# A fused audio tower: eight spread copies put on VectorE, and a new written-out order for all engines

## The diff under test

`keep_spread` for layer L1 goes from ScalarE's list to VectorE's (8 calls); for L0 it stays on ScalarE. Nothing else of the work changes hands. `JOB_ORDER` and the lists of TensorE, ScalarE, VectorE and GpSimd for the first three stages are replaced by new ones with the same calls in another order; SyncE's program and the loop over L1's experts are the same. The orders are long, so the diff shows the new function and, of each kind of list, a stretch.

```diff
+            def keep_spread(L, i):
+
+                wait(dve, L.mix_done, i)
+                wait_written(dve, L, (i, SPREAD))
+                b, _ = L.jobs[i, SPREAD]
+                dve.tensor_copy(inv_rows[:, :, :], job_bank[b][:, :].rearrange("p (c n) -> p c n", c=DC)).then_inc(job_free[b], 1)
...
 # TensorE, in L1's attention
-            turn_probs(L1, 2, 1, 1); turn_probs(L1, 2, 1, 2); turn_probs(L1, 2, 1, 3); turn_normed(L1, 4); project_v(L1, 3)
-            turn_inverse(L1, 2); values(L1, 2, 1); scores(L1, 3, 1); project_qk(L1, 4, 1); spread_inverse(L1, 2); turn_ffn_in(L1, 1)
-            project_qk(L1, 4, 0); turn_probs(L1, 3, 0, 0); turn_probs(L1, 3, 0, 1); turn_probs(L1, 3, 0, 2); turn_probs(L1, 3, 0, 3)
-            route(L1, 1); project_out(L1, 2); scores(L1, 4, 0); values(L1, 3, 0); turn_probs(L1, 3, 1, 0); turn_probs(L1, 3, 1, 1)
+            turn_probs(L1, 2, 1, 0); turn_probs(L1, 2, 1, 1); turn_probs(L1, 2, 1, 2); turn_probs(L1, 2, 1, 3); project_v(L1, 3)
+            turn_inverse(L1, 2); turn_normed(L1, 4); values(L1, 2, 1); scores(L1, 3, 1); spread_inverse(L1, 2); project_qk(L1, 4, 1)
+            project_qk(L1, 4, 0); turn_ffn_in(L1, 1); turn_probs(L1, 3, 0, 0); turn_probs(L1, 3, 0, 1); turn_probs(L1, 3, 0, 2)
+            route(L1, 1); scores(L1, 4, 0); turn_probs(L1, 3, 0, 3); project_out(L1, 2); values(L1, 3, 0); turn_probs(L1, 3, 1, 0)
...
 # ScalarE, in L1's attention
-            keep_turned(L1, 0, 1, 2); exponentials(L1, 1, 0, 0); keep_normedT(L1, 2); exponentials(L1, 1, 0, 1); keep_v(L1, 1)
-            exponentials(L1, 1, 0, 2); shared_silu(7, 2); keep_inverse(L1, 0); exponentials(L1, 1, 0, 3); keep_q(L1, 2)
-            keep_spread(L1, 0); keep_turned(L1, 1, 0, 0); keep_turned(L1, 1, 0, 1); exponentials(L1, 1, 1, 0)
```

More of the change, by code:

```diff
@@ L966, in _ @@
-            values(L0, 2, 1); turn_inverse(L0, 2); turn_normed(L0, 4); project_v(L0, 3); scores(L0, 3, 1); spread_inverse(L0, 2)
-            project_qk(L0, 4, 1); project_qk(L0, 4, 0); turn_probs(L0, 3, 0, 0); turn_probs(L0, 3, 0, 1); turn_probs(L0, 3, 0, 2)
-            turn_probs(L0, 3, 0, 3); scores(L0, 4, 0); count(L0, 0); project_out(L0, 2); conv(6, 1); turn_probs(L0, 3, 1, 0)
-            values(L0, 3, 0); turn_probs(L0, 3, 1, 1); turn_ffn_in(L0, 1); turn_probs(L0, 3, 1, 2); turn_probs(L0, 3, 1, 3)
@@ L980, in _ @@
-            spread_inverse(L0, 5); turn_probs(L0, 6, 0, 0); turn_probs(L0, 6, 0, 1); turn_probs(L0, 6, 0, 2)
-            turn_probs(L0, 6, 0, 3); turn_ffn_in(L0, 4); count(L0, 3); scores(L0, 7, 0); values(L0, 6, 0); turn_probs(L0, 6, 1, 0)
-            turn_probs(L0, 6, 1, 1); project_out(L0, 5); turn_probs(L0, 6, 1, 2); turn_probs(L0, 6, 1, 3); scores(L0, 7, 1)
-            turn_inverse(L0, 6); route(L0, 4); turn_probs(L0, 7, 0, 0); values(L0, 6, 1); spread_inverse(L0, 6)
-            shared_gate_up(0, 0); project_v(L0, 7); count(L0, 4); shared_gate_up(0, 1); turn_ffn_in(L0, 5); project_out(L0, 6)
@@ L989, in _ @@
-            count(L0, 6); route(L0, 7); shared_gate_up(2, 0); shared_gate_up(2, 1); shared_gate_up(2, 2); count(L0, 7)
+            conv(0, 0); conv(0, 1); conv(1, 1); conv(1, 0); turn_normed(L0, 0); project_qk(L0, 0, 0); project_qk(L0, 0, 1)
+            project_v(L0, 0); scores(L0, 0, 0); conv(2, 1); conv(2, 0); turn_normed(L0, 1); turn_probs(L0, 0, 0, 0)
+            turn_probs(L0, 0, 0, 1); project_qk(L0, 1, 0); scores(L0, 0, 1); project_qk(L0, 1, 1); conv(3, 1); conv(3, 0)
+            turn_probs(L0, 0, 0, 2); turn_probs(L0, 0, 0, 3); scores(L0, 1, 0); turn_probs(L0, 0, 1, 0); values(L0, 0, 0)
@@ new lines, in _ @@
+            turn_probs(L0, 0, 1, 1); turn_probs(L0, 0, 1, 2); turn_probs(L0, 0, 1, 3); turn_normed(L0, 2); project_v(L0, 1)
+            values(L0, 0, 1); scores(L0, 1, 1); turn_probs(L0, 1, 0, 0); turn_inverse(L0, 0); project_qk(L0, 2, 1)
+            project_qk(L0, 2, 0); spread_inverse(L0, 0); turn_probs(L0, 1, 0, 1); conv(4, 0); turn_probs(L0, 1, 0, 2)
+            turn_probs(L0, 1, 0, 3); conv(4, 1); scores(L0, 2, 0); values(L0, 1, 0); turn_probs(L0, 1, 1, 0)
+            turn_probs(L0, 1, 1, 1); turn_probs(L0, 1, 1, 2); project_out(L0, 0); turn_probs(L0, 1, 1, 3); project_v(L0, 2)
@@ new lines, in _ @@
+            turn_inverse(L0, 1); values(L0, 1, 1); scores(L0, 2, 1); turn_normed(L0, 3); spread_inverse(L0, 1)
+            turn_probs(L0, 2, 0, 0); project_qk(L0, 3, 0); turn_probs(L0, 2, 0, 1); turn_probs(L0, 2, 0, 2); conv(5, 0)
+            project_qk(L0, 3, 1); turn_probs(L0, 2, 0, 3); project_out(L0, 1); values(L0, 2, 0); scores(L0, 3, 0)
+            turn_ffn_in(L0, 0); turn_probs(L0, 2, 1, 0); turn_probs(L0, 2, 1, 1); conv(5, 1); turn_probs(L0, 2, 1, 2); route(L0, 0)
+            turn_probs(L0, 2, 1, 3); turn_inverse(L0, 2); scores(L0, 3, 1); values(L0, 2, 1); project_v(L0, 3)
@@ new lines, in _ @@
+            spread_inverse(L0, 2); turn_ffn_in(L0, 1); turn_probs(L0, 3, 0, 0); turn_probs(L0, 3, 0, 1); turn_normed(L0, 4)
+            conv(6, 0); project_qk(L0, 4, 1); project_out(L0, 2); project_qk(L0, 4, 0); count(L0, 0); conv(6, 1); route(L0, 1)
+            turn_probs(L0, 3, 0, 2); turn_probs(L0, 3, 0, 3); turn_probs(L0, 3, 1, 0); scores(L0, 4, 0); values(L0, 3, 0)
+            turn_probs(L0, 3, 1, 1); turn_probs(L0, 3, 1, 2); turn_probs(L0, 3, 1, 3); project_v(L0, 4); turn_inverse(L0, 3)
@@ new lines, in _ @@
+            turn_normed(L0, 5); values(L0, 3, 1); scores(L0, 4, 1); turn_probs(L0, 4, 0, 0); turn_probs(L0, 4, 0, 1); conv(7, 1)
+            conv(7, 0); spread_inverse(L0, 3); project_qk(L0, 5, 0); turn_probs(L0, 4, 0, 2); turn_probs(L0, 4, 0, 3)
+            project_qk(L0, 5, 1); count(L0, 1); turn_ffn_in(L0, 2); values(L0, 4, 0); scores(L0, 5, 0); turn_probs(L0, 4, 1, 0)
+            turn_probs(L0, 4, 1, 1); turn_probs(L0, 4, 1, 2); turn_probs(L0, 4, 1, 3); route(L0, 2); project_v(L0, 5)
+            turn_inverse(L0, 4); values(L0, 4, 1); scores(L0, 5, 1); project_out(L0, 3); turn_normed(L0, 6); turn_probs(L0, 5, 0, 0)
@@ new lines, in _ @@
+            spread_inverse(L0, 4); turn_probs(L0, 5, 0, 1); project_qk(L0, 6, 1); turn_probs(L0, 5, 0, 2); project_qk(L0, 6, 0)
+            turn_probs(L0, 5, 0, 3); project_out(L0, 4); count(L0, 2); scores(L0, 6, 0); values(L0, 5, 0); turn_probs(L0, 5, 1, 0)
+            turn_probs(L0, 5, 1, 1); turn_probs(L0, 5, 1, 2); turn_probs(L0, 5, 1, 3); turn_ffn_in(L0, 3); project_v(L0, 6)
+            route(L0, 3); values(L0, 5, 1); turn_normed(L0, 7); scores(L0, 6, 1); turn_inverse(L0, 5); turn_probs(L0, 6, 0, 0)
@@ new lines, in _ @@
+            project_qk(L0, 7, 1); project_qk(L0, 7, 0); spread_inverse(L0, 5); turn_probs(L0, 6, 0, 1); turn_probs(L0, 6, 0, 2)
+            turn_probs(L0, 6, 0, 3); count(L0, 3); scores(L0, 7, 0); project_out(L0, 5); values(L0, 6, 0); turn_ffn_in(L0, 4)
+            turn_probs(L0, 6, 1, 0); turn_probs(L0, 6, 1, 1); turn_probs(L0, 6, 1, 2); route(L0, 4); turn_probs(L0, 6, 1, 3)
+            shared_gate_up(0, 0); turn_inverse(L0, 6); scores(L0, 7, 1); values(L0, 6, 1); turn_probs(L0, 7, 0, 0)
+            turn_probs(L0, 7, 0, 1); spread_inverse(L0, 6); turn_probs(L0, 7, 0, 2); shared_gate_up(0, 1); project_v(L0, 7)
@@ new lines, in _ @@
+            project_out(L0, 6); turn_probs(L0, 7, 0, 3); turn_ffn_in(L0, 5); count(L0, 4); shared_gate_up(0, 2); route(L0, 5)
+            values(L0, 7, 0); turn_probs(L0, 7, 1, 0); turn_probs(L0, 7, 1, 1); turn_inverse(L0, 7); turn_ffn_in(L0, 6)
+            turn_probs(L0, 7, 1, 2); turn_probs(L0, 7, 1, 3); spread_inverse(L0, 7); count(L0, 5); route(L0, 6); values(L0, 7, 1)
+            shared_gate_up(1, 0); project_out(L0, 7); shared_down(0); count(L0, 6); shared_gate_up(1, 1); turn_ffn_in(L0, 7)
@@ L1017, in _ @@
-            turn_probs(L1, 1, 1, 1); turn_probs(L1, 1, 1, 2); turn_probs(L1, 1, 1, 3); turn_ffn_in(L1, 0); turn_inverse(L1, 1)
-            scores(L1, 2, 1); route(L1, 0); values(L1, 1, 1); spread_inverse(L1, 1); project_v(L1, 2); turn_normed(L1, 3)
-            turn_probs(L1, 2, 0, 0); turn_probs(L1, 2, 0, 1); turn_probs(L1, 2, 0, 2); turn_probs(L1, 2, 0, 3); project_qk(L1, 3, 0)
-            project_out(L1, 1); project_qk(L1, 3, 1); count(L1, 0); values(L1, 2, 0); turn_probs(L1, 2, 1, 0); scores(L1, 3, 0)
@@ L1025, in _ @@
-            turn_probs(L1, 3, 1, 2); turn_probs(L1, 3, 1, 3); turn_normed(L1, 5); project_v(L1, 4); values(L1, 3, 1)
-            turn_inverse(L1, 3); scores(L1, 4, 1); count(L1, 1); spread_inverse(L1, 3); project_qk(L1, 5, 0)
-            turn_probs(L1, 4, 0, 0); turn_probs(L1, 4, 0, 1); turn_probs(L1, 4, 0, 2); turn_ffn_in(L1, 2); turn_probs(L1, 4, 0, 3)
+            turn_probs(L1, 0, 1, 1); turn_probs(L1, 0, 1, 2); turn_probs(L1, 0, 1, 3); project_v(L1, 1); turn_normed(L1, 2)
+            turn_inverse(L1, 0); values(L1, 0, 1); scores(L1, 1, 1); turn_probs(L1, 1, 0, 0); turn_probs(L1, 1, 0, 1)
@@ new lines, in _ @@
+            shared_gate_up(7, 2); spread_inverse(L1, 0); project_qk(L1, 2, 0); turn_probs(L1, 1, 0, 2); project_out(L1, 0)
```

(96 more changed lines are left out.)

509 lines of the change are left out of this document (204 added, 305 removed).

## What the kernel has to compute

```python
h = _L0_tok_ref(x, ...)                                   # einsum, mean of two, LayerNorm
h = h + _L0_attn_ref(_layernorm(h), Wq, Wk, Wv, Wo)
h = h + _L0_ffn_ref(_layernorm(h), router, 16 experts, shared)
h = h + _L1_attn_ref(_layernorm(h), w_qkv, w_out)
h = h + _L1_ffn_ref(_layernorm(h), gate, 64 experts)
# attention, per head:
scores = einsum('bqhd,bkhd->bhqk', q, k) / scale
attn = softmax(where(causal, scores, NEG_INF))
out = einsum('bhqk,bkhd->bqhd', attn, v)
```

## The kernel as it stood

| | us |
|---|---|
| median of three runs | 1126.71 |
| the profiled execution, its own time | 1126.23 |
| its span in the profile | 1124.4 |
| PE busy | 1056.8 (94%) |
| PEld busy | 888.2 (79%) |
| ACT busy | 525.7 (47%) |
| DVE busy | 486.9 (43%) |
| POOL busy | 323.1 (29%) |

### Profiler output for the unedited kernel

The page is one execution under the profiler, slowest core; times in us unless marked ns, Lnnn a source line. Parts: engine busy times, 40 slices in busy tenths (PEclk is TensorE's granted clock), DMA queues, the critical chain, the costliest instruction groups (busy, mean ns, idle before and its releaser), DMA issues.

```text
span 1124.4 us, 23451 instructions
## 1 busy us (share of the span) xinstructions
PE 1056.8 (94%) x7376; PEld 888.2 (79%) x7376; DVE 486.9 (43%) x2589; ACT 525.7 (47%) x1904; POOL 323.1 (29%) x319
## 2 busy tenths in 40 slices
PE   5999998899999999899998199999999999999996
PEld 4888876776666668677776199999999999999995
DVE  3678998722322223568988422222222222222221
ACT  0899999521112111999998033232333332323331
POOL 4231542423343433003235612121222222121222
PEclk8999999999999999999999689999999999999998
DMA  9922010155566634029111199999999898999980
GB/s 328 376 97 104 21 35 26 49 162 135 129 165 158 161 79 99 1 100 388 36 33 40 31 349 310 315 313 314 316 318 317 308 312 305 312 315 322 320 283 10
DMA packets 152005, 219.03 MB, mean 195 GB/s; under 512 B 15423, under 2 KB 124438, under 8 KB 151409
## 3 DMA queue, kind: packets, MB, share of 16 engines
q1 hardware_dynamic: 132976, 203.41, 52.4%
q0 software_dynamic: 18944, 14.62, 7.2%
HBM read 184.74 MB, written 43.09 MB: 203 GB/s over the span
## 4 chain that ended last, share of the span: by engine, by line
PE 80%; ACT 9%; DVE 4%; issue 3%; POOL 2%; DMA 1%; POOLq 0%; SPq 0%; DVEq 0%; ACTq 0%
PE bank L1070 21%; PE bank L1083 19%; PE bank L940 9%; ACT probs L1146 6%; PE bank L950 6%; PE bank L795 4%; PE bank L827 3%; PE bank L908 3%; PE bank L776 2%; PE bank L818 2%; PE bank L917 2%; PE bank L841 2%; PE bank L804 2%; PE bank L926 1%; PE bank L868 1%
## 5 line engine op out<-in xcount | busy, mean ns | idle before, releaser
L1313 ACT ACTIVATE dhidT<-bank,b1T 128x128 f32<-128x128 f32 x512 | 145.9, 368 | 308.7 <-PE bank L1070 308.7
L1070 PE MATMUL bank<-probsT,arena 128*128 128x128 f32 x2048 | 241.1, 276 | 0.1
L1070 PEld LDWEIGHTS bank<-probsT,arena 128*128 128x128 f32 x2048 | 235.7, 193 | 0.5 <-DVE probsT L1719 0.5
L1083 PE MATMUL bank<-arena,dhidT 128*128 128x256 f32 x1024 | 231.5, 379 | 0.0
L1083 PEld LDWEIGHTS bank<-arena,dhidT 128*128 128x128 f32 x1024 | 189.8, 190 | 23.1
L748 POOL DMA_INDIRECT out<-probsT,slot_token x64 | 98.6, 1540 | 376.0 <-DMA out<-probsT,slot_token 304.5
L1146 ACT ACTIVATE probs<-probs,neg_max 128x128 f32<-128x128 f32 x512 | 197.6, 393 | 1.6 <-DVE neg_max L1405 1.4
L1737 DVE TENSOR_TENSOR probsT<-bank,b_wide 128x256 f32<-128x256 f32 x64 | 27.2, 425 | 346.4 <-PE bank L1083 346.4
L1405 DVE CUSTOM_DVE_ANT_0 probs<-bank,mask 128x128 f32<-128x128 f32 x512 | 112.7, 283 | 14.5 <-PE bank L818 14.1
L719 POOL DMA_INDIRECT stream<-arena,slot_token x48 | 72.6, 1514 | 128.8 <-DVE arena L1599 99.7
L940 PE MATMUL bank<-rowsT,arena 128*128 128x320 f32 (+1 forms) x384 | 109.2, 436 | 0.5 <-DMA arena<-L_ffn_w_up 0.5
(11 more groups left out here) (158 smaller groups left out, 1334.6 us busy)
## 6 DMA issues: line engine op xcount, KB each, us to landing
arena<-L_ffn_w SPq DMA_DIRECT2D x128, 1024.0 KB, 7.2
rows<-zeros SPq DMA_DIRECT2D x13, 1024.0 KB, 9.8
drows<-rows SPq DMA_DIRECT2D x64, 132.0 KB, 7.7
arena<-L_ffn_w_gate SPq DMA_DIRECT2D x16, 352.0 KB, 4.3
arena<-L_ffn_w_up SPq DMA_DIRECT2D x16, 352.0 KB, 5.6
early<-rows SPq DMA_DIRECT2D x16, 264.0 KB, 3.2
early<-x SPq DMA_DIRECT2D x8, 512.0 KB, 6.7
arena<-L_ffn_w_down SPq DMA_DIRECT2D x16, 256.0 KB, 2.7
```

Source lines behind the costliest of these rows:

```text
L1070: mm = pe.matmul(bank[2 + 2 * (u % 2) + half][:, jj * P:(jj + 1) * P], w1_sb[u][:, c, j * P:(j + 1) * P], drowsT[:, u % 2, c, :], start=c ...
L1083: last_ = pe.matmul(bank[6 + u % 2][:, 0:D], dhidT[:, u % 2, j, :], w2_sb[u][:, j, :], start=j == 0, stop=j == J1 - 1)
L1313: last_ = act.activation(dhidT[:, u % 2, j, :], bank[2 + 2 * (u % 2) + half][:, jj * P:(jj + 1) * P], ACT.Gelu, bias=b1T[:, j, bass.ds(e, 1)])
```

## A guess before measuring

ScalarE was taken to bound L1's attention, with TensorE the next bound; 1126.7 - 3 (L1's copies) - 1 (L0's attention) gave 1122.7 us, likeliest 1122.5, range 1114 to 1130 us.

## On the chip

New time over old: 1.0086, so slower.

The change made the kernel slower. The changed kernel took 1136.43 us in the median (1134.21 to 1137.14) and the kernel before, measured beside it, 1125.74 us (1124.8 to 1129.36): ratio 1.0086, 95% interval 1.0075 to 1.0098, or some 10 us. The profiled execution after has a span of 1133.0 us against 1124.4.

What follows compares the result with a forecast made beforehand.

Steps and rivals of the forecast that it cites:

- Eight copies of 0.57 us leave ScalarE: L1's attention: ScalarE, which bounds, is freed of 4.6 us; TensorE becomes the next bound, so 3 us counted as won.
- TensorE's changes of form: Switches between turns and products, about 0.11 us each; 16 saved in both layers, 1.8 us, of which 1 us counted in L0's attention.
- a slower end, 1131 us: VectorE, 89 to 91% busy late, delays copies or greatest scores, and rewritten lists lose elsewhere; chance of slower overall 0.19.
- The experts of L0, for which I counted nothing: L0's experts: no gain counted, as the sets of turns and products look alike in number.

## Looking back

### Why the prediction was wrong

Measured were 1136.43 us (before: 1125.74, ratio 1.0086, a loss of some 10 us). The forecast was 1122.5 us, a gain of 4, with a range up to 1130 us.

The main cause is that ScalarE's new list puts the SiLUs of L0's shared expert one by one between exponentials of L1's softmax. Each such detour needs two loads of ScalarE's function tables, 1.28 us each, and the loads in L1's attention rise from 5 to 11. With three of these SiLUs replaced by plain copies, so that the loads were 5 again and no order was changed, the changed kernel took 1124.2 us, 12.2 less than as it was. With four of the SiLUs merely grouped it took 1128.5.

The Trainium skill, page "ScalarE: Activation LUTs", section "Rules for kernel authors", says to group functions by table set and to finish one set before switching. These runs agree: the grouping alone gave 7.9 us. The same page, section "What ACT_TABLE_LOAD costs", counts about 1.28 us for the load and about 1.38 more for a drain; the trace agrees with the first number and not with the second, since two switches and a SiLU of 0.38 us took 3.0 us together (456.48 to 459.48).

Point by point:

- Eight copies of 0.57 us leave ScalarE, the busiest engine of L1's attention, and I counted 3 us as won. The reading was right, the gain did not come: between the first and the last output projection of L1 the kernel took 128.96 us instead of 127.33. Why this stretch is longer was not isolated; it was 128.9 to 129.0 us in every run of the new order with the copies on VectorE. What the move is worth depends on the order around it. The old order with only the copies moved took 1134.97 us against 1126.81, as VectorE came to them late and held a job bank; the new order with the copies put back on ScalarE took 1144.13.
- The step that failed is the treatment of the order. I took ScalarE's work as fixed but for the copies, and priced the new lists only by TensorE's changes of form. The order of calls decides how many table loads there are. The six more took 7.7 us, and that could be read from the new list: `shared_silu(6, 1)`, `(6, 2)`, `(7, 0)` and `(7, 1)` each have an exponential before and behind them. With TensorE starved by them, its clock fell to 0.50 in one stretch of 5 us, worth about 2.3 us more (an estimate: half of the 4.59 us that it was busy there). The forecast did name a slower end, 1131 us, in which the rewritten lists lose elsewhere what they win, but it did not say what they would lose and gave it no term in the sum.
- I counted 1 us in L0's attention for fewer changes of form on TensorE, one a pair or 16 in both layers, judged from a stretch of the list. This premise was false. Over TensorE's whole lists, the changes between turns (of a tile, through the identity) and products are 86 before and 86 after in the part ahead of L0's experts, 31 and 39 within L0's experts, and 70 and 76 behind them. Counted by every change from one kind of call to another they are 370 before and 383 after. The last output projection of L0 began at 208.05 us instead of 207.55.
- The experts of L0, for which I counted nothing, took 206.26 us instead of 207.84, the same to 0.01 us in all runs with the new order. Fewer changes between turns and products cannot be why, as there are eight more. About 0.5 us is a wait that the old order had (TensorE was busy 39.47 of the 40 us from 340 on, and all 40 after); the rest stays open.
- The way to a slower end that I named, VectorE too full to take the copies in time, did happen to the old order, but not to the new one.
- There is a second loss that the forecast did not price: GpSimd's adds of pairs 6 and 7 were moved ahead of the last scatter and met VectorE's one-hot of pair 7, of which one comparison took 3.18 us; one of this shape takes 0.18 us otherwise. With the two adds put behind the scatter, the kernel took 1131.29 us (ratio 1.0040 instead of 1.0086). The Trainium skill, page "SBUF — State Buffer", section "Who interferes with whom", describes a port pair that VectorE and GpSimd share as a lock, which a VectorE tensor_tensor with both inputs in SBUF contends for; the trace agrees, as VectorE's comparison reads two SBUF tiles and ended 0.06 us after GpSimd's second add. Which of the two was first the trace does not settle: the record of the comparison begins at 220.90 us, 0.6 us ahead of that of the first add.

With both losses repaired, the SiLUs grouped and the adds put behind, the kernel took 1125.67 us against 1126.68, ratio 0.9984 (0.9972 to 0.9996). So the change did contain a gain, buried under two side effects of the order, but it is a quarter of the 4 us that I forecast and not the gain that I forecast: L1's attention took 203.8 us as a whole against 203.5 before, and L0's experts, counted at nothing, 1.6 us less. With three SiLUs replaced by copies L1's attention took 198.9 us, so the new order may hold more there; how much of that is the moved copies and how much the lighter work of that run was not isolated.

### What to carry to other kernels

When an order of work is rewritten, read each engine's new list for what the order itself costs: on ScalarE, the switches between functions of different tables, as a call of 0.4 us that stood alone cost 3 us here. A count of such switches over the whole list, and of TensorE's changes of form, would have shown both mistakes of this forecast; a stretch of the list did not. Check the one list against the others for instructions of VectorE and GpSimd that now fall together. In this kernel it mattered less which engine a small copy out of a scarce bank was given to than how soon that engine came to it: on average 0.4 us behind the product in the changed kernel, and 2.4 and 2.2 us in the two runs that moved the copies alone and took longer by 7 to 8 us. So a copy and the order around it have to be moved together.

### What was not expected of the hardware

VectorE's comparison for the one-hot was not let in between GpSimd's two adds, which ran back to back from 221.51 to 224.02 us: it ended at 224.08, behind both. An earlier VectorE instruction met one such add in the same way: two that write `ffn_in`, from 213.18 us, took 1.50 us together while GpSimd's add ran from 212.95 to 214.21; in L1's attention two of them took 0.73.

Most of the drop of TensorE's clock came after the engine had been nearly idle, 1.13 us busy of 5. The clock was then granted at 0.50 for the next 5 us, in which TensorE was busy for 4.59, and at 0.91 for the 5 us behind them. With three SiLUs replaced by copies the granted clock was 1.00 throughout that stretch.

The same idle stretch need not have the same price. Ahead of the count of pair 7 TensorE idled 2.6 us in each run with the collision. In the changed kernel's profile the clock behind it stayed at 1.00; in the run with the SiLUs grouped it was 0.66 from 225 to 230 us, and in the run with the spread copies put back 0.51. The stretch from L0's last output projection to its experts took 31.18, 32.77 and 34.31 us.
